# Expert bias carried by row 0 of the contraction, in a fused state-space and top-2 expert block

## The diff under test

Feature 0 of the normalized activations is set to the constant 1. Row 0 of every expert's weights is subtracted from all rows, and row 0 itself is then replaced by the expert's bias, so two matmuls per unit give product and bias together. The subtraction is done on the chip: row 0 of the 2048 weight columns is loaded, negated on GpSimd, stored to a DRAM tensor, and then added to all 128 x 2 rows of the 2 MB of weights in SBUF by one accumulating DMA that GpSimd issues after the state scaling of step 2 (`SHIFT_STEP`). The gate's weights are shifted by one small GpSimd subtraction. The matmul with bias rows, the splitting of the bias on GpSimd, VectorE's bias adds, the relu from SBUF and the eight DMAs that repeated the bias for VectorE are gone.

```diff
+        negated = nc.dram_tensor("negated", (1, NE * DI), F32).ap()
...
+            sp.dma_start(first[:], ew_in[0, 0, :].rearrange("(p j) -> p j", p=P)).then_inc(ld_first, 16)
...
-            def repeat_bias():
-
-                sp.wait_ge(in_ready, H * NB // PAIR)
-                sp.wait_ge(u_done, NB)
-                sp.wait_ge(yz_done, 2)
-                for e in range(NE):
-                    row = eb_in.rearrange("(e q) j -> e (q j)", e=NE)[e:e + 1, :]
-                    sp.dma_start(bias_rows(e), row.broadcast_to([P, DI])).then_inc(ld_bias, 16)
-
             def store(b, t):
                 sp.wait_ge(res_done, updates(b, t))
                 sp.dma_start(out[b, t * P:(t + 1) * P, :], x1[:, b, t, :]).then_inc(stored, 16)
 
             turn_parts(0)
             sp.dma_start(ew[:], ew_in).then_inc(ld_ew, 16)
-
-            sp.wait_ge(eb_split, 5)
-            sp.wait_ge(eb_cleared, 1)
-            for part in range(PARTS):
-                sp.dma_start(eb_rows[part:part + 1, :], ebp[:, part, :]).then_inc(eb_moved, 16)
+            sp.wait_ge(first_negated, 1)
+            sp.dma_start(negated.rearrange("o (p j) -> (o p) j", p=P), first[:]).then_inc(negated_out, 16)
             for tasks in SCHEDULE:
                 for task in tasks:
                     if task[0] == "low":
                         turn_parts(task[1])
-                    if task[0] == "gate" and task[1] == NB - 2:
-                        repeat_bias()
+                    if task == ("gate", 0):
+                        sp.wait_ge(ew_shifted, 16)
+                        sp.dma_start(ew[0:1, 0, :], eb_in).then_inc(ld_bias, 16)
                     if task[0] in ("combine", "finish"):
                         store(task[1], task[2])
                     if task[0] == "onto" and task[2] % NE == NE - 1:
...
             nc.gpsimd.memset(ones[:], 1.0).then_inc(ones_made, 1)
 
-            pool.wait_ge(ld_eb, 16)
-            nc.gpsimd.tensor_copy(ebp[:, 0, :], eb[:]).then_inc(eb_split, 1)
-            pool.wait_ge(eb_split, 1)
-            nc.gpsimd.tensor_tensor(eb_rest[:], eb[:], ebp[:, 0, :], ALU.subtract).then_inc(eb_split, 1)
-            pool.wait_ge(eb_split, 2)
-            nc.gpsimd.tensor_copy(ebp[:, 1, :], eb_rest[:]).then_inc(eb_split, 1)
-            pool.wait_ge(eb_split, 3)
-            nc.gpsimd.tensor_tensor(eb[:], eb_rest[:], ebp[:, 1, :], ALU.subtract).then_inc(eb_split, 1)
-            pool.wait_ge(eb_split, 4)
-            nc.gpsimd.tensor_copy(ebp[:, 2, :], eb[:]).then_inc(eb_split, 1)
-            nc.gpsimd.memset(eb_rows[:], 0.0).then_inc(eb_cleared, 1)
+            nc.gpsimd.memset(xn[:, :, 0:1], 1.0).then_inc(xn_ones, 1)
             pool.wait_ge(ld_vec, 16)
-
-
+            nc.gpsimd.tensor_tensor(gate_w[:].rearrange("p k e -> p (k e)"), v("gate_w"), v("gate_w0"),
+                                    ALU.subtract).then_inc(gate_shifted, 1)
+
+            pool.wait_ge(ld_first, 16)
+            nc.gpsimd.tensor_scalar(first[:], first[:], -1.0, None, ALU.mult).then_inc(first_negated, 1)
+
+            def shift_weights():
+
+                pool.wait_ge(ld_ew, 16)
+                pool.wait_ge(negated_out, 16)
+                row = negated.rearrange("o (k c) -> o k c", k=1).broadcast_to([P, 2, NE * DI])
+                nc.gpsimd.dma_start(ew[:], row, accum_op=ALU.add).then_inc(ew_shifted, 16)
...
                     scale_states(i)
+                if i == SHIFT_STEP:
+                    shift_weights()
                 for task in SCHEDULE[NU * i] + SCHEDULE[NU * i + 1]:
...
-                    nc.scalar.activation(xn[:, t, :], x1[:, b, t, :], ACT.Identity, scale=rstd2[:, b, t:t + 1],
+                    nc.scalar.activation(xn[:, t, 1:], x1[:, b, t, 1:], ACT.Identity, scale=rstd2[:, b, t:t + 1],
...
-                if biased_by_vector(b, unit):
-                    await_read(act, "expert", b, unit)
-                    relu = relus[:, tile % 2, e * DI:(e + 1) * DI]
-                    nc.scalar.activation(relu, relu, ACT.Relu, scale=mask[:, b, unit // NE, e:e + 1]).then_inc(masked, 1)
-                    return
...
-            def add_bias(b, unit):
-
-                if not biased_by_vector(b, unit):
-                    return
-                if unit == 1:
-                    dve.wait_ge(ld_bias, 16 * NE)
-                t, e = divmod(unit, NE)
-                ps = await_slot(dve, "expert", b, unit)
-                nc.vector.tensor_tensor(relu_of(b, t, e, e + 1), ps, bias_rows(e), ALU.add).then_inc(
-                    free_of("expert", b, unit), 1)
-
-            def await_relu(b, unit):
-
-                if biased_by_vector(b, unit):
-                    dve.wait_ge(masked, unit)
-                else:
-                    await_read(dve, "expert", b, unit)
-
             def fold_late(b, t):
 
                 for e in (NE // 2 - 2, NE // 2 - 1):
-                    await_relu(b, t * NE + e)
+                    await_read(dve, "expert", b, t * NE + e)
...
-                gate_w = v("gate_w").rearrange("p (k e) -> p k e", k=2)
+                if b == 0:
+                    pe.wait_ge(gate_shifted, 1)
                 for t in range(NT):
                     for k in range(2):
                         ins = nc.tensor.matmul(ps[:, t * NE:(t + 1) * NE], xnt[:, b, t, k, :], gate_w[:, k, :],
                 t, e = divmod(unit, NE)
                 cols = slice(e * DI, (e + 1) * DI)
                 if b == 0 and unit == 0:
-                    pe.wait_ge(ld_ew, 16)
-                    pe.wait_ge(eb_moved, 16 * PARTS)
-                    pe.wait_ge(ones_made, 1)
+                    pe.wait_ge(ew_shifted, 16)
+                    pe.wait_ge(ld_bias, 16)
                 ps = open_slot(pe, "expert", b, unit)
-                rows = biased_by_vector(b, unit)
-                if not rows:
-                    nc.tensor.matmul(ps, ones[:], eb_rows[:, cols], start=True, stop=False)
                 for k in range(2):
-                    ins = nc.tensor.matmul(ps, xnt[:, b, t, k, :], ew[:, k, cols], start=(k == 0 and rows),
-                                           stop=(k == 1))
+                    ins = nc.tensor.matmul(ps, xnt[:, b, t, k, :], ew[:, k, cols], start=(k == 0), stop=(k == 1))
...
+        rows(np.tile(np.asarray(L0_ffn_gate_w)[0], 2)),
...
-        "eb_in": np.asarray(L0_ffn_expert_b).reshape(P, NE * DI // P),
+        "eb_in": np.asarray(L0_ffn_expert_b).reshape(1, NE * DI),
...
```

More of the change, by code:

```diff
@@ L66 @@
 for _name, _n in (("conv_w", H * DC), ("conv_b", H), ("dt_b", H), ("a_log", H * NK * NJ), ("d", H), ("g", 2),
-                  ("gate_b", NE), ("gate_w", 2 * NE), ("iota", NE), ("power", NB * H)):
+                  ("gate_b", NE), ("gate_w", 2 * NE), ("gate_w0", 2 * NE), ("iota", NE), ("power", NB * H)):
     COLS[_name] = slice(_at, _at + _n)
@@ L97 @@
 FINISH_BEHIND = (1, 2, 10, 11)
+SHIFT_STEP = 2
 AHEAD_OF_C = ('low',)
@@ L132, in extra @@
     return {NE // 2 - 1: [("fold", b, tile)], NE - 3: [("add", b, tile)], NE - 1: [("sum", b, tile)]}.get(e, [])
-def biased_by_vector(b, unit):
-    return b == NB - 1 and 0 < unit < UNITS - 1
 def schedule():
@@ L219, in flamingo_block @@
         spread = sb("spread", [PARTS * STRIP, NK, P], BF16)
+        first = sb("first", [P, NE * DI // P])
         gather = sb("gather", [P, NK, STRIP])
@@ L223, in flamingo_block @@
         ew = sb("ew", [P, 2, NE * DI])
-        eb = sb("eb", [P, NE * DI // P])
         a_exp = sb("a_exp", [P, H * NK * NJ])
@@ L233, in flamingo_block @@
         var_eps = sb("var_eps", [P, NB * H])
+        gate_w = sb("gate_w", [P, 2, NE])
         rstd = sb("rstd", [P, NB * H])
@@ L236, in flamingo_block @@
         neg_mean_rstd = sb("neg_mean_rstd", [P, NB * H])
-        ebp = sb("ebp", [P, PARTS, NE * DI // P], BF16)
-        eb_rest = sb("eb_rest", [P, NE * DI // P])
-        eb_rows = sb("eb_rows", [P, NE * DI], BF16)
         ones = sb("ones", [P, P], BF16)
@@ L288, in flamingo_block @@
         ld_w, ld_xp, ld_vec, ld_sel, ld_x = sem("ld_w"), sem("ld_xp"), sem("ld_vec"), sem("ld_sel"), sem("ld_x")
-        ld_direct, ld_bias = sem("ld_direct"), sem("ld_bias")
-        masked = sem("masked")
-        ld_eb, ld_ew, eb_moved = sem("ld_eb"), sem("ld_ew"), sem("eb_moved")
+        ld_direct, ld_bias, ld_first = sem("ld_direct"), sem("ld_bias"), sem("ld_first")
+        ew_shifted, gate_shifted = sem("ew_shifted"), sem("gate_shifted")
+        ld_ew, first_negated, negated_out = sem("ld_ew"), sem("first_negated"), sem("negated_out")
         turned_out = [sem(f"turned_out{part}") for part in range(PARTS)]
@@ L294, in flamingo_block @@
         stored = sem("stored")
-        ones_made, eb_split, eb_cleared = sem("ones_made"), sem("eb_split"), sem("eb_cleared")
+        ones_made, xn_ones = sem("ones_made"), sem("xn_ones")
         z_vars, z_rstd, z_bias = sem("z_vars"), sem("z_rstd"), sem("z_bias")
@@ L357, in kept @@
             return conv[:].rearrange("p h c -> p (h c)")[:, tile * DI:(tile + 1) * DI]
```

(17 more changed lines are left out.)

## The program it belongs to

```python
x = x + jnp.tanh(g_xattn[0]) * xattn(ctx_1024, _layernorm(x, axis=-1), ...)
x = x + jnp.tanh(g_ffn[0]) * ffn(_layernorm(x, axis=-1), ...)

def ffn(x, gate_w, gate_b, expert_w, expert_b):
    gate_logits = jnp.einsum('nsd,de->nse', x, gate_w) + gate_b
    _, top_idx = jax.lax.top_k(gate_logits, 2)
    all_out = jax.nn.relu(jnp.einsum('nsd,edo->nseo', x, expert_w) + expert_b)
    sel = jnp.take_along_axis(all_out, top_idx[..., None], axis=2)
    return sel.mean(axis=2)
```

## Where the time went without the edit

| what | value |
| --- | --- |
| time, median of 3 runs | 204.21 us (202.06 to 204.81) |
| time of the profiled execution | 201.7 us |
| its span in the profile | 199.9 us |
| PE busy | 175.3 us (88%) |
| DVE busy | 174.8 us (87%) |
| ACT busy | 127.2 us (64%) |
| POOL busy | 122.4 us (61%) |
| bytes moved by DMA | 13.49 MB |
| granted clock, mean | 0.878 |

### Profiler output for the unedited kernel

The page is one execution under the profiler, slowest core; times in us unless marked ns, Lnnn a source line. Parts: engine busy times, 40 slices in busy tenths (PEclk is TensorE's granted clock), DMA queues, the critical chain, the costliest instruction groups (busy, mean ns, idle before and its releaser), DMA issues.

```text
span 199.9 us, 3015 instructions
## 1 busy us (share of the span) xinstructions
PE 175.3 (88%) x984; PEld 100.6 (50%) x984; DVE 174.8 (87%) x300; ACT 127.2 (64%) x282; POOL 122.4 (61%) x95
## 2 busy tenths in 40 slices
PE   8699996469865889899898999999999999899993
PEld 7269761024220134433465556566565666677761
DVE  0795999999999999969999979988898796699994
ACT  2487669998945445866578486567578473334552
POOL 0051339559964957976799999999999591200000
PEclk9999996559755558965899999999999999999999
DMA  5900334923511021050010417400000000001020
GB/s 190 352 17 3 92 92 134 358 68 105 160 50 52 0 71 37 1 156 0 3 56 0 107 43 183 144 0 0 0 3 2 0 0 5 0 26 50 28 84 26
DMA packets 18368, 13.49 MB, mean 67 GB/s; under 512 B 1864, under 2 KB 17712, under 8 KB 18224
## 3 DMA queue, kind: packets, MB, share of 16 engines
q1 hardware_dynamic: 17024, 12.19, 20.3%
q10 hardware_dynamic: 1328, 1.10, 1.8%
HBM read 9.08 MB, written 4.19 MB: 66 GB/s over the span
## 4 chain that ended last, share of the span: by engine, by line
PE 30%; POOL 20%; DVE 19%; issue 15%; ACT 8%; DMA 6%; POOLq 1%; SPq 1%; DVEq 0%; ACTq 0%
PE work L1154 10%; POOL state L581 9%; DVE state L852 7%; DVE du_ps L843 4%; DMA ctx<-ctxt 3%; PE du_ps L1067 3%; PE y_ps L1111 3%; PE du_ps L1035 3%; ACT da L632 2%; PE delta_ps L1067 2%; PE work L1051 2%; POOL vals_rest L499 2%; ACT gate_z L647 2%; DVE x L969 2%; DVE relus L921 2%
## 5 line engine op out<-in xcount | busy, mean ns | idle before, releaser
L581 POOL TENSOR_TENSOR state<-state,c_rep 128x1024 f32<-128x1024 f32 x31 | 73.3, 2373 | 17.8 <-DVE state L852 17.6
L852 DVE TENSOR_TENSOR_SCAN state<-da,du_ps 128x512 f32<-128x512 f32 x64 | 77.3, 1210 | 0.1
L632 ACT ACTIVATE da<-delta_ps,a_neg 128x256 f32<-128x256 f32 x128 | 53.2, 472 | 18.9 <-PE delta_ps L1067 14.8
L1154 PE MATMUL work<-ew,xnt 128*128 128x256 f32 x256 | 64.8, 385 | 0.4
L843 DVE TENSOR_TENSOR du_ps<-du_ps,b_rep 128x512 f32<-128x512 f32 x64 | 43.6, 682 | 7.2 <-PE du_ps L1067 5.7
L1154 PEld LDWEIGHTS work<-ew,xnt 128*128 128x128 f32 x256 | 44.6, 193 | 9.8 <-DVE relus L921 2.0
L736 ACT ACTIVATE relus<-work,mask 128x256 f32<-128x256 f32 x50 | 23.8, 475 | 31.2 <-PE work L1154 25.4
L1067 PE MATMUL du_ps<-stack,spread 96*128 96x512 bf16 x60 | 27.4, 457 | 11.4 <-DVE state L852 9.5
L1067 PE MATMUL delta_ps<-stack,spread 96*128 96x512 bf16 x60 | 27.5, 459 | 0.0
L1111 PE MATMUL y_ps<-state,gather 128*32 128x256 f32 x256 | 23.6, 451 | 0.0
L1067 PEld LDWEIGHTS du_ps<-stack,spread 96*128 96x128 bf16 x60 | 6.3, 104 | 29.9 <-DVE state L852 17.0
(11 more groups left out here) (104 smaller groups left out, 211.2 us busy)
## 6 DMA issues: line engine op xcount, KB each, us to landing
turn<-parts SPq DMA_DIRECT2D x9, 256.0 KB, 2.6
stack<-turn SPq DMA_DIRECT2D x18, 128.0 KB, 2.9
ew<-ew_in SPq DMA_DIRECT2D x1, 2048.0 KB, 8.0
xs<-x_in ACTq DMA_DIRECT2D x1, 1024.0 KB, 8.4
out<-x SPq DMA_DIRECT2D x8, 128.0 KB, 1.7
turn<-parts SPq DMA_DIRECT2D x6, 128.0 KB, 1.9
stack<-turn SPq DMA_DIRECT2D x12, 64.0 KB, 2.2
ctx<-ctxt SPq DMA_DIRECT2D x2, 256.0 KB, 4.5
```

The source lines that it names most:

```text
L581: nc.gpsimd.tensor_tensor(strips, strips, c_wide, ALU.mult).then_inc(scaled, 1)
L632: ins = nc.scalar.activation(da[:, m % DA_RING, cols], delta_ps[:, m % 2, cols], ACT.Exp, scale=a_neg[:, at:at + 1])
L852: nc.vector.tensor_tensor_scan(state[:, m // NU % RING, cols], da[:, m % DA_RING, :], du_ps[:, m % DU_RING, :], 0.0, ALU.mult, ALU.add).th ...
L1154: ins = nc.tensor.matmul(ps, xnt[:, b, t, k, :], ew[:, k, cols], start=(k == 0 and rows), stop=(k == 1))
```

## Timing with the edit

Slower: a run takes 0.69% more time than it did.

The changed kernel takes 203.76 us (median of 22 runs, 202.43 to 205.52) and the kernel before 202.28 us (median of 22 runs, 201.67 to 204.81). The ratio is 1.0069, with a 95% interval of 1.0041 to 1.0097: slower by 0.7%, within 2% but outside the uncertainty. The ratio is that of the mean times and leaves out the slowest execution of each kernel (205.52 and 204.81 us), which counts as a slow run. The 204.21 us known ahead of the prediction was the median of the first three runs. The profiled execution of the changed kernel took 203.27 us, its span is 201.5 us (199.9 us before).

The account below looks back on a forecast made before the run. It took TensorE as full late in the steps, with GpSimd close behind, and earlier a full VectorE with second-sequence inputs just in time through DRAM. 204.2 - 5 + 3 = 202.2 us; predicted 202 us, range 198 to 207.

Parts of the forecast that it names:

- 5 gained, 3 lost: Whole kernel: 2 us gained in the steps and 3 us in the tail, against 1 us for GpSimd's issue and 2 us for slower transfers.
- if they take a third longer, that is 2 us: Second sequence's inputs through DRAM: the 2 MB accumulating DMA competes with two transfers of 5.2 us together, costing 2 us.
- The strongest way to a slower end: Around the accumulating DMA: both transfers double (5.2 us), GpSimd is held 3 us, against 3 us of gain; about 209 us.
- No slack, so both pass through: Second sequence's inputs: VectorE is full there, so GpSimd's issue and the slower transfers pass through, 3 us lost.
- GpSimd's issue, estimated at 1 us: At about 44 us, just ahead of the subtraction on the chain: issuing the accumulating DMA costs 1 us.
- The gain in the steps, 2 us: In the steps: 38 bias matmuls removed, some 4.5 us of TensorE, counted as 2 us because GpSimd is nearly full.
- The gain in the tail, 3 us: In the tail: 1.5 us from 12 bias matmuls, plus VectorE's 14 bias adds no longer blocking a PSUM slot; 3 us.
- The starting point: The time of the kernel before from which the forecast counted its gains and losses: 204.2 us.

## Review

### Why the prediction was wrong

**Main cause.** The change was forecast to win about 2 us (5 gained, 3 lost) and lost about 1.5 us (203.76 against 202.28 us). What decided it is the accumulating DMA that GpSimd issues after step 2, at 44.4 us. With this transfer moved to step 7 (66.5 us), where the stores of the second sequence have landed, and nothing else changed, the kernel took 198.55 us in place of 203.76 us, 5.2 us less, and with it left out 198.40 us. So the rest of the change is worth 3.8 us and this one transfer costs 5.2 to 5.4 us. It fills the DMA engines (share busy 1.03 from 52 to 60 us, 0.36 before) while the second sequence's inputs go through DRAM on a path that was already just in time. Two of the three stores on it took 11.4 and 9.8 us where they took 2.6 and 2.6 us, TensorE waited 9.2 us instead of 1.8 us, and VectorE, which had been full, lost 4.9 us. By the traces this delay passes to the end unchanged.

**The step that failed: "if they take a third longer, that is 2 us".** The place and the direction were right: the store and the gather that bring the second sequence's inputs were named as the point of contact, and VectorE as having no slack. The size was not. The two took 12.6 us (9.79 and 2.76) instead of 5.2 us (2.63 and 2.53), 2.4 times as long, and all but 0.2 us of the excess lies in the store. The prediction gave no source for "a third". What the runs show is close to waiting until the big transfer is through. With a plain 2 MB copy in its place the first store landed 0.4 us behind the copy's end (56.0 and 55.6 us), with only 1 MB added 0.6 us behind it (53.8 and, by its 8.5 us from 44.7 us, 53.2 us). With 2 MB added, the last two were issued at about 49 and at 52.4 us and landed near 60.5 and 62.2 us, where the transfer ended near 60 us.

The counts of packets in the trace show how the bandwidth was divided. From 53 to 57 us the accumulating transfer moved 99 packets with 0.81 MB and the store 93 packets with 0.05 MB: nearly the same number, of very different size. The same holds for 48 to 52 us with 1 MB added, 97 and 96 packets. The Trainium skill, in "DMA: Bandwidth & Descriptors", section "Queues, rings and completion order", says that a DMA engine takes turns between its queues and moves a whole packet of one before it switches. The equal counts agree with that; how many of the profile's packets make one turn, no run here shows. They also show why the first store with 2 MB added, issued at 45.2 us, got through in 2.9 us: its packets began at 46.1 us and nearly all had moved by 47.5 us, while the first of the big transfer came after 47.0 us. With the plain copy and with 1 MB, the big transfer's first packets came at 46.2 and 46.5 us and the store's first only after 48 us. What makes the big transfer begin earlier or later is open.

**The length of the transfer was never costed.** The prediction gave it no duration. The profile before had a row to start from, SyncE's plain load of the same 2 MB:

```profile
ew<-ew_in SPq DMA_DIRECT2D x1, 2048.0 KB, 8.0
```

That alone, begun at 45 us, reaches to 53 us and past the issue of the last store at 51.3 us. The added one took 13.1 us with no stores beside it and 15.6 us with them.

**The strongest way to a slower end** was the right mechanism, put at 209 us: both transfers doubled, 5.2 us, and GpSimd held for 3 us, 8.2 us of cost together. The two more than doubled as a sum, by the store alone (9.79 us for 2.63 us), and GpSimd was held for 1.42 us, yet the cost was 5.2 us. VectorE had 4.0 us of work for the third sequence to put into the gap (58.16 to 62.15 us), so of the 8.5 us by which the inputs came late it lost 4.9 us. "No slack, so both pass through" counted the engine as full without asking what in its queue could run without the late input.

**GpSimd's issue, estimated at 1 us** without a row behind it, took 1.42 us, and the last part was ready 1.1 us later. It was charged separately, though, and at step 7, where GpSimd also has a subtraction waiting behind it, it cost nothing that can be measured.

**The gain in the steps, 2 us,** held. With a bf16 matmul over rows of zeros put back ahead of 50 units, and the transfer at step 7, the kernel took 2.05 us more, and the steps were 2.1 us longer in the trace. Of the 4.5 us that 38 matmuls at 0.12 us would make, less than half lay on the path, as TensorE shares that stretch with a GpSimd that is busy 9.7 of 10 us and a VectorE that is busy 8.6 (9.4 after the change).

**The gain in the tail, 3 us,** was some 2.3 us in the traces, from the start of the last two scans to the end (35.5 us before, 33.3 us in the changed kernel). With VectorE's way out of PSUM put back, the kernel took 1.6 us more: four waits of 0.5 us for a slot. The 13 bias matmuls of that stretch gave some 0.8 us in the trace (34.0 us with them, 33.2 us without) and not the 1.5 us that were counted for 12.

**The starting point.** The forecast of 202 us began from the 204.21 us of three runs. The kernel before is at 202.3 us in 22 runs, so the prediction's own terms would have given 200.3 us, 3.5 us below the measured time. That 203.76 us lies so near to the forecast of 202 us is luck: a starting point 1.9 us too high made up for more than half of that gap.

### What to carry to other kernels

Before a large transfer is put into a full stretch, write down its interval, from the nearest row of the same size, and lay the short transfers that a path waits for over it; one that falls inside may land only when the large one is through. Look also at what the issuing queue has in order behind the short one: with the plain copy, the last store, ready at 52.1 us, was issued only at 56.9 us, behind gathers that waited for the first. Then move the large transfer, if it has slack: these weights weren't needed before the first expert at 94.9 us, and issued five steps later, at 66.5 us, the same transfer was free. When an input comes late, what the waiting engine loses is the delay less the work in its queue that doesn't need the input. And compare traces instruction by instruction before a time is put down to the edit: one execution with 1 MB added took 200.91 us, and its excess over the run at step 7 came from a stretch at the lower clock near 102 us, not from the late inputs.

### What the runs showed of the hardware

- A 2 MB DMA from GpSimd that adds to SBUF took 13.1 us alone (issued at step 7), where SyncE's plain load of the same size took 8.0 us. As a plain copy from GpSimd, with stores beside it, it took 11.0 us. GpSimd's issue was 1.42 us with the addition and 0.94 us without.
- A 256 KB store of parts, 2.6 us undisturbed, took up to 11.4 us beside it. It was held up by a plain copy (10.6 us) as by an accumulating one.
- While both were moving, GpSimd's queue and SyncE's got nearly the same number of packets (99 and 93 in 4 us), one of some 8 KB for one of 0.5 KB, so the store got 0.05 MB where the large transfer got 0.81 MB.
- A bf16 matmul of 256 columns whose record shows 0.28 us cost 0.04 us of the kernel's time each (2.05 us for 50) in a kernel whose TensorE is busy 86% of the span.
